# Where the returned halves, the split of the next states and the stores stand in an LSTM stage

**Profiler page.** One profiled execution on the slowest core, in us unless ns is written; L12 is line 12 of the kernel. 1 busy time (PEld: TensorE's weight loads), 2 busy tenths in 40 slices (PEclk: granted clock), 3 DMA queues, 4 the chain that ended last, 5 costly groups with the idle time before them and its releaser, 6 DMA issues. The chain is left out here.

```text
span 2120.8 us, 36004 instructions
## 1 busy us (share of the span) xinstructions
PE 1788.9 (84%) x9123; PEld 1401.7 (66%) x9135; DVE 1662.3 (78%) x6975; ACT 1218.7 (57%) x2962; POOL 121.9 (6%) x343
## 2 busy tenths in 40 slices
PE   3688899988857873699979999996898889889884
PEld 2576677766633331466657888885788778878874
DVE  5899999999998987777786666664787887787773
ACT  1155555555536764477745666665666666666662
POOL 0001110111000000100011211200000000000000
PEclk7555555555559997799999999998899999999996
DMA  4200000000000000000001112111001110110111
GB/s 109 72 1 0 0 0 0 0 0 0 0 1 1 1 1 1 1 3 8 5 4 21 20 29 60 20 29 26 35 10 32 41 18 24 40 41 6 36 21 21
DMA packets 48381, 39.02 MB, mean 18 GB/s; under 512 B 6365, under 2 KB 41886, under 8 KB 48030
## 3 DMA queue, kind: packets, MB, share of 16 engines
q1 hardware_dynamic: 48286, 37.89, 8.5%
HBM read 20.57 MB, written 17.30 MB: 18 GB/s over the span
## 5 line engine op out<-in xcount | busy, mean ns | idle before, releaser
L1837 ACT ACTIVATE x<-ls_gates,ls_lbias 128x256 f32<-128x256 f32 (+2 forms) x624 | 304.5, 564 | 71.3 <-PE ls_gates L1799 44.6
L1766 PE MATMUL ls_gates<-ls_Xhi,ls_Wih_hi 128*128 128x256 f32 (+2 forms) x624 | 212.0, 352 | 55.4 <-DVE ls_Xhi L1936 45.4
L1766 PE MATMUL ls_gates<-ls_Xhi,ls_Wih_lo 128*128 128x256 f32 (+2 forms) x624 | 207.6, 345 | 0.0
L644 ACT ACTIVATE eig_mu<-eig_pS,tiny 128x1 f32<-128x1 f32 x126 | 32.9, 261 | 243.2 <-PE eig_pS L711 243.2
L1766 PEld LDWEIGHTS ls_gates<-ls_Xhi,ls_Wih_hi 128*128 128x128 f32 x624 | 126.9, 203 | 68.6 <-DVE ls_Xhi L1936 49.8
L1883 ACT ACTIVATE x<-x 128x512 f32<-128x512 f32 (+2 forms) x144 | 70.2, 488 | 127.6 <-DVEq L1922 127.6
L1766 PE MATMUL ls_gates<-ls_Xlo,ls_Wih_hi 128*128 128x256 f32 (+2 forms) x624 | 141.2, 345 | 2.3 <-DVE ls_Xlo L1941 2.0
L718 PE MATMUL eig_pP<-IAQ,eig_u 128*128 128x128 f32 x252 | 97.1, 486 | 43.7 <-DVE eig_u L495 41.8
L1559 ACT ACTIVATE g_lane<-g_B 128x512 f32<-128x512 f32 x128 | 76.4, 597 | 98.6 <-PE g_B L1641 44.1
L1766 PEld LDWEIGHTS ls_gates<-ls_Xhi,ls_Wih_lo 128*128 128x128 f32 x624 | 127.0, 204 | 8.0
L718 PEld LDWEIGHTS eig_pP<-IAQ,eig_u 128*128 128x128 f32 x252 | 61.0, 301 | 101.0 <-DVE eig_u L495 101.0
(11 more groups left out here) (491 smaller groups left out, 4903.6 us busy)
## 6 DMA issues: line engine op xcount, KB each, us to landing
rest<-x SPq DMA_DIRECT2D x128, 64.0 KB, 2.4
x<-rest SPq DMA_DIRECT2D x8, 1024.0 KB, 4.9
out<-x SPq DMA_DIRECT2D x256, 32.0 KB
x<-in_Wih SPq DMA_DIRECT2D x1, 1024.0 KB, 4.8
x<-in_Whh SPq DMA_DIRECT2D x1, 1024.0 KB, 6.6
scratch<-g_lane SPq DMA_DIRECT2D x32, 16.0 KB
L_W<-in_L_W SPq DMA_DIRECT2D x2, 128.0 KB
g_sm_s<-scratch SPq DMA_DIRECT2D x1, 256.0 KB, 2.6
```

The costliest lines, as they stand in the source:

```text
L1766: return nc.tensor.matmul(G[l][:, q, 0:n].rearrange("p (w b) -> p w b", b=LB), Wx[w][:, w0 + q * P:w0 + (q + 1) * P], view(X(i, l, part), ...
L1837: return nc.scalar.activation(g[l][GATE[q]][:, 0:n], G[l][:, GATE[q], 0:n], ACT.Tanh if q == "g" else ACT.Sigmoid, bias=bias[:, (skip - 1) ...
```

**Old kernel.**

| what | before |
|---|---|
| median of the runs | 2124.47 us |
| the profiled execution's time | 2122.59 us |
| its span | 2120.8 us |
| PE busy | 1788.9 us (84%) |
| DVE busy | 1662.3 us (78%) |
| ACT busy | 1218.7 us (57%) |
| a turn of the stage, 1878 to 1954 us | 76.00 us: PE 68.52, DVE 60.44, ACT 50.17 |
| the next turn, 1954 to 2028 us | 74.00 us: PE 66.58, DVE 59.79, ACT 49.77 |
| from 2096 us to the end | 24.80 us: DVE 0.69, stores |

**Reference program.**

```python
for p in range(1, MAX_SKIP + 1):          # MAX_SKIP = 4
    nw = Tv // p                          # Tv = 128 nodes
    wins = h[:, :nw * p, :].reshape(Bv * nw, p, Hd)
    last = _lstm_last(Wih[p - 1], Whh[p - 1], bih[p - 1], bhh[p - 1], wins)
    idx = jnp.arange(nw) * p + (p - 1)
    h = h.at[:, idx, :].set(last.reshape(Bv, nw, Hd))
return h                                  # x = x + h
```

**Modification.**

`PREPARE` goes from step 3 (skip 2, second step) to step 8 (skip 4, second step). The returns of the turn before, which stood one by one behind the steps of skip 1 and behind the first step of skip 2, go to two steps: half 0 of both lanes to step 4 (first of skip 3), half 1 to step 7 (first of skip 4). On TensorE they stand in front of the step's own matmuls, on VectorE behind its products. The first use of the gate f bank afterwards (steps 5 and 8) waits for the lane's add. A lane's rows are stored in 8 transfers of one batch (16 partitions, 64 KB) rather than in 16 transfers of 8 partitions (32 KB).

```diff
--- before.py
+++ after.py
@@ -1721,13 +1721,14 @@
     plan = [(1, 0, q * (P // 2), P // 2) for q in range(2)]
     plan += [(p_, s, 0, P // p_) for p_ in range(2, SKIPS + 1) for s in range(p_)]
     K = len(plan)
-    PREPARE = 3
+    PREPARE = 8
+    RETURNS = {4: 0, 7: 1}
     step = sem("p6_step"); in_ready = sem("p6_in"); gates_ready = sem("p6_gates"); acts_ready = sem("p6_acts")
     cell_ready = sem("p6_cell"); tanh_ready = sem("p6_tanh"); hidden = sem("p6_hidden"); back = sem("p6_back"); res = sem("p6_res"); stored = sem("p6_stored")
     ig_made = sem("p6_ig_made"); ig_ready = sem("p6_ig"); f_ready = sem("p6_f"); hidden_lo = sem("p6_hidden_lo"); ident_ready = sem("p6_ident"); x_back = [sem(f"p6_x_back{t}") for t in range(2)]; cut = sem("p6_cut")
     GATE = {"i": 0, "f": 1, "g": 2, "o": 3}
     UNITS = [(k, l) for k in range(2) for l in range(LLANES)]
-    assert plan[PREPARE][:2] == (2, 1) and LTURNS % 2 == 0
+    assert all(plan[k][1] == 0 for k in RETURNS) and PREPARE > max(RETURNS) and LTURNS % 2 == 0
 
     def view(t, skip, s, w1, nw):
         first = w1 * skip + s
@@ -1778,9 +1779,9 @@
 
                     p.wait_ge(hidden, num(i, k - 1, l))
                 for q in gates:
-                    if k == PREPARE and q == GATE["f"] and i:
-
-                        p.wait_ge(res, part_of(i - 1, 1, l))
+                    if k - 1 in RETURNS and q == GATE["f"] and i:
+
+                        p.wait_ge(res, part_of(i - 1, RETURNS[k - 1], l))
                     of_states(q, 0, 0)
                     of_states(q, 1, 0)
                 if not s and skip > 1:
@@ -1818,14 +1819,13 @@
             for i in range(LTURNS):
                 for u, (k, l) in enumerate(UNITS):
                     of_window(i, k, l)
-                    if i and u:
-                        half, lane = UNITS[u - 1]
-                        returned(i - 1, half, lane)
                 for k in range(2, K):
                     for l in range(LLANES):
+                        if i and k in RETURNS:
+
+                            p.wait_ge(acts_ready, num(i, k - 1, l))
+                            returned(i - 1, RETURNS[k], l)
                         of_window(i, k, l)
-                        if i and k == 2 and l == 0:
-                            returned(i - 1, 1, 1)
             for half, l in UNITS:
                 if not half:
                     p.wait_ge(acts_ready, num(LTURNS - 1, K - 1, l))
@@ -1975,13 +1972,13 @@
             for i in range(LTURNS):
                 for l in range(LLANES):
                     sp.wait_ge(res, part_of(i, 1, l))
-                    for t in range(NB):
-                        sp.dma_start(out[i * (LLANES * LB) + l * LB:i * (LLANES * LB) + (l + 1) * LB, t:P:NB, :],
-                                     xr[i % 2][t * LB:(t + 1) * LB, l * W:(l + 1) * W].rearrange("b (j d) -> b j d", d=P)).then_inc(stored, 16)
+                    for b in range(LB):
+                        sp.dma_start(out[i * (LLANES * LB) + l * LB + b, :, :].rearrange("(j t) d -> t j d", t=NB),
+                                     xr[i % 2][b:P:LB, l * W:(l + 1) * W].rearrange("t (j d) -> t j d", d=P)).then_inc(stored, 16)
                 if i + 2 < LTURNS:
-                    sp.wait_ge(stored, 16 * NB * LLANES * (i + 1))
+                    sp.wait_ge(stored, 16 * LB * LLANES * (i + 1))
                     load(i + 2)
-            sp.wait_ge(stored, 16 * NB * LLANES * LTURNS)
+            sp.wait_ge(stored, 16 * LB * LLANES * LTURNS)
 
 
 def build(nc, D, scratch, rest, out):
```

**After the run.** The edit hardly moved the run time (+0.42%).

The changed kernel takes 2135.81 us (median of 7 runs, 2132.92 to 2136.96) against 2124.88 us of the kernel before, timed on the same chips: a ratio of 1.0042 with a 95% interval of 1.0031 to 1.0053, so it is slower by some 11 us.

What follows compares the result with a forecast made beforehand. The prediction took SyncE's store queue to bound the end and mostly the chain through DVE to bound the LSTM turns, with PE in places. It summed -13 -13 +10 +16 +5.5 = +5 us to 2129 us, range 2115 to 2140.

Steps and rivals of the forecast that it cites:

- within 0.3%: Whole kernel: time within 0.3% of the kernel before; chance 0.42.
- no real difference: Whole kernel: the summed +5 us, giving 2129 us, was called no real difference.
- slower: Whole kernel: the changed kernel takes longer than the kernel before; chance 0.38.
- 16 stores of 64 KB: End of the kernel, SyncE queue: 16 issues take 10.3 us in place of 23.64 us for 32; -13 us.
- the splits in skip 4: Second step of skip 4: two splits, 1.14 us each on the chain, paid in full; +2.3 in seven turns, +16 us.
- the two adds at the first step of skip 4: First step of skip 4, DVE on the chain: two adds paid in full; +1.4 in seven turns, +10 us.
- TensorE's wait of gate f for the add in skip 3: Skip 3: transposes fit PE's wait, but the next step's gate f waits for the add; +0.8 in seven turns, +5.5 us.
- skip 1 and 2 without the returns: Skip 1 and first step of skip 2: DVE 2.5 us earlier, PE takes over after 1.9; seven turns, -13 us.
- The way to slower that the prediction named: Skips 3 and 4: PE's two new waits lower its clock; matmuls cost about 1.5 us more each turn; 2140 us.

**Why the prediction was right or wrong.**

The prediction was 2129 us, within 0.3% of before, in a range of 2115 to 2140 us. The time is 2135.8 us, 0.4 to 0.5% more than before: inside the range, but beyond what was called no real difference; "slower", which came, had been given 0.38 and "within 0.3%" 0.42. The main cause of the measured outcome is that the splits of the next states were moved from skip 2 into the second step of skip 4, where both VectorE and ScalarE are on the path: the interval from step 8 to step 9 (the start of one tanh to that of the next step) went from 5.79 to 8.07 us in seven turns, +16.0 us. Moving the splits alone in the kernel before gave the same interval; that kernel took 2159.5 us, 34 us more than before, of which 16 us stand in this interval and the rest where the granted clock fell more often. Against the splits stand the stores, -13.9 us when they alone were changed. What tips the sum to slower by 11 us is that the returns (the finished states of a turn, brought back by transposes on TensorE and adds on VectorE) made the parts of the turn that now hold them 13.6 us longer and the front, which they left, only 5.7 us shorter. Point by point:

1. That 16 stores of 64 KB take 10.3 us in place of the 23.64 us of 32 stores, -13 us: right. The last 16 issues take 10.21 us, and with the new stores alone the kernel takes 2111.1 us.
2. That the splits in skip 4 are paid in full, +2.3 us in seven turns, +16 us: right in size. The reason was incomplete. With VectorE's subtraction cut to 8 columns only 1.13 us of the 2.28 us came back; ScalarE's two copies of 1.05 us hold the rest.
3. That the two adds at the first step of skip 4 cost 1.4 us, +10 us: 1.29 us on the average, and partly by luck. Four of the seven turns of before had a stretch at half clock there and none of the seven in the changed kernel has one; against the three turns without it the price is 1.9 us (9.38 for 7.52 us). It was also put down to two adds on VectorE, and the path is TensorE's wait of 1.6 us for the add of lane 0: with both adds cut to 8 columns 0.53 us came back, the price of one, and with the same adds one place earlier 0.78 us. The rest of the 1.9 us was not isolated.
4. That TensorE's wait of gate f for the add in skip 3 costs 0.8 us, +5.5 us: right in its cause, since 0.86 us came back with the adds one place earlier. The size, 0.80 us on the average of turns 1 to 6, is a net: before had a stretch at half clock in this part in every turn and the changed kernel has none, and no run separates the two.
5. That skip 1 and 2 without the returns give 1.9 us in each turn, -13 us: this is the step that failed. It was 0.85 us, and 5.7 us over seven turns. The mechanism holds: in three turns of a kernel that only had the adds of the returns one place earlier, whose front has no stretch at half clock, the same matmuls take 26.3 us, 1.8 us less than the 28.06 us of before (0.25 us of it may be the split's, which also left skip 2: turn 7 of before has none there and takes 27.80 us). What the sum left out is the clock: the transposes also broke up TensorE's idle time there. Without them it stands idle for 2.8 us, the granted clock falls to 0.5 in every turn from 1 to 7 of the changed kernel, and 0.9 us of the gain goes back. The idle time alone does not bring the fall: those three turns have it too.
6. Nothing was put down for turn 0, beyond its split, since no returns fall into it. It lost 5.4 us, 3.1 us besides its split, with the same matmuls as before. Its stretches at half clock lie elsewhere, and the one in skip 1 is of double length. Five other kernels have the split in the same place and the same matmuls in turn 0: four take 75.9 to 76.5 us for it and one 79.3 us as the changed kernel does. So these 3 us go with where the stretches fall, and not with the work that was moved.

With the sizes measured in the two traces: -14.1 (the stores: the end is shorter by 13.7 us though turn 7 in it lost 0.4 us) - 5.7 (the front) + 5.3 (skip 3) + 8.3 (first step of skip 4) + 16.0 (the splits) + 3.1 (turn 0) + 0.6 (the stage starts later) = +13.5 us, against 13.4 us between the traces and 10.9 us between the medians. The way to slower that the prediction named, a clock brought down by the two new waits in skips 3 and 4, did not happen: turns 1 to 7 have no stretch at 0.5 there. It came down in the front instead.

What is shown and what is not: that identical instructions run at one clock or the other with the moment at which they come is shown by turns 1 and 2 of before (6.21 and 5.11 us from step 7 to step 8) and by turn 0 (79.33 us in the changed kernel, 76.47 us in one that only had additional matmuls in later turns). What one stretch costs in the front is shown by equal work with and without it (26.3 and 27.1 to 27.6 us). Why a stretch falls into one turn and not into another wasn't isolated, so a few us of any sum for this kernel stay open. The changed kernel with the splits alone put back was not run; the price of the splits rests on the interval, on turn 7, which has no split and takes 5.79 us, and on the kernel in which they alone were moved.

**What to carry to other kernels.**

Before work is moved into an idle slot of one engine, look at the chains of all engines that the work holds, and at who waits for its last instruction: here the transposes fitted into TensorE's idle time, and the add behind them made TensorE wait for 1.7 us, of which 0.9 us went when the add stood one place earlier on VectorE. The step that took the splits is bound by the chain from engine to engine: it had no room for 1.1 us on VectorE nor for 1.05 us on ScalarE. Where the granted clock falls in TensorE's idle stretches, matmuls that are taken out of one give back part of their gain, and an edit in one place moves half-clock stretches in others. So compare stage by stage over all turns, and compare turns at the same clock: here an average over the turns made a price of 1.9 us look like 1.3 us.

**What the runs showed of the hardware.**

- The granted clock fell to 0.5 (1.2 GHz) after idle times of TensorE of 2.8 us in skip 1 in turns 1 to 7 of the changed kernel. With the adds one place earlier the same idle time, 2.76 us in turn 2, had no fall behind it. Before the change TensorE waited 2.10 us for the states at the first step of skip 4 in turn 6 with no fall, and 2.09 us in turn 5 with the half clock behind it. A stretch at 0.5 cost 0.9 us in the front and 1.1 to 1.2 us in skip 4.
- Moving the splits (2.3 us of VectorE's work and 2.1 us of ScalarE's a turn) to another step took the mean granted clock over seven turns from 0.96 to 0.92, and PE's busy time from 471 to 499 us for the same matmuls.
- A store of 8 partitions with 64 pieces of 512 B took 0.70 us to issue, one of 16 partitions with 128 such pieces 0.60 us. Here the number of transfers set the time of the queue, and not the bytes.
